# Layer three: the extra value row's product from rounded halves, as one product of 96 rows, in two column parts in the second sublayer

### Which function is being tuned?

```python
def _cross_attention(q_in, kv_in, wq, bq, wk, bk, wv, bv, wo, bo, bias_k, bias_v):
    qh = (q_in @ wq + bq).reshape(b, q_len, H, K)        # H, K = 16, 128
    kh = (kv_in @ wk + bk).reshape(b, t, H, K)
    vh = (kv_in @ wv + bv).reshape(b, t, H, K)
    kh = jnp.concatenate([kh, jnp.broadcast_to(bias_k, (b, 1, H, K))], axis=1)
    vh = jnp.concatenate([vh, jnp.broadcast_to(bias_v, (b, 1, H, K))], axis=1)
    logits = jnp.einsum('bqhk,bthk->bhqt', qh, kh) / scale
    weights = jax.nn.softmax(logits, axis=-1)
    ctx = jnp.einsum('bhqt,bthk->bqhk', weights, vh).reshape(b, q_len, H * K)
    return ctx @ wo + bo
x = res + _cross_attention(h, xf_1, ...)   # first sublayer (at = 0)
x = res + _cross_attention(h, xf_2, ...)   # second sublayer (at = 1)
```

### What does the change do?

The probabilities are kept in `pbs`, 96 columns wide: the rounded value in columns 0 to 15 and 64 to 79, the remainder in columns 32 to 47, zeros elsewhere. The product's other side is `BWs`, 96 rows: the rounded `BW` in rows 0 to 15 and 32 to 47, its remainder in rows 64 to 79. So one float32r product of 96 rows gives the three terms. `BWs` is made by one more float32 product, with the selection matrix `sel`, once for each sublayer. In the second sublayer the product is issued in two parts of 128 columns. The spare space of the layer is smaller by what the new tiles take.

```diff
-        pbT = self.ring("l2_pbT", 1, [H2, GB, S], F32, scope)
+        pbT = self.ring("l2_pbT", 1, [H3, GB, S], F32R, scope)        # H3 = 96
...
+        self.pbs, self.BWs, self.sel = sb("l2_pbs", [P, GB, H3], F32R), sb("l2_bws", [H3, D], F32R), sb("l2_sel", [H2, H3])
...
         def values(n):
             at, hg, g, h = items[n]
+            if hg == H2 // HG - 1 and h == HG - 1:
+                pl.emit("l2_pbs", at, g)
...
                     pl.free("l2_bw", at, hg)
+                    if last:
+                        pl.bank(proj, "l2_bws", at)
+                        pl.emit("l2_bws", at)
+                        pl.free("l2_bws", at)
...
-            e.activation(pt.t[:].rearrange("h b t -> h (b t)"), bk.t[0:H2, :], ACT.Copy).then_inc(bk.slot.empty, 1)
+            e.activation(pt.t[:].rearrange("h b t -> h (b t)"), bk.t[0:H3, :], ACT.Copy).then_inc(bk.slot.empty, 1)
... (VectorE, once, in l2_bw)
+                    e.tensor_scalar(self.pbs[:].rearrange("p b h -> p (b h)"), self.ident[:, 0:1].to_broadcast([P, GB * H3]), 0.0, None,
+                                    ALU.mult).then_inc(sem("dve.l2_pbs:z"), 1)
+                    e.memset(self.sel[:], 0.0).then_inc(sem("dve.l2_sel"), 1)
+                    q.wait_ge(sem("dve.l2_sel"), 1)
+                    for i in range(H3 // 32):
+                        e.tensor_copy(self.sel[:, 32 * i:32 * i + H2], self.ident[0:H2, 0:H2]).then_inc(sem("dve.l2_sel"), 1)
...
+                if at:
+                    q.wait_ge(*pl.event(("full", "l2_bws", at - 1)))
... (VectorE, new)
+        def l2_bws(at):
+            bk = use["l2_bws", at]
+            q.wait_ge(*pl.event(("full", "l2_bws", at)))
+            if at:
+                q.wait_ge(*pl.done("pe.l2_out_bias", at - 1, G - 1))
+            e.tensor_copy(self.BWs[:], bk.t[0:H3, 0:D]).then_inc(sem("dve.l2_bws:hi"), 1)
+            q.wait_ge(*pl.done("dve.l2_bws:hi", at))
+            e.tensor_tensor(self.BWs[64:H3, :], bk.t[64:H3, 0:D], f32(self.BWs[64:H3, :]), ALU.subtract).then_inc(bk.slot.empty, 1)
+        def l2_pbs(at, g):
+            n = self.items.index((at, H2 // HG - 1, g, HG - 1))
+            pb, last = self.pb[:, g * GB:(g + 1) * GB, :], (at, g - 1) if g else (at - 1, G - 1)
+            q.wait_ge(sem("dve.l2_pbs:z"), 1)
+            q.wait_ge(*pl.done("pool.l2_norm:b", n))
+            if last[0] >= 0:
+                q.wait_ge(*pl.event(("full", "l2_pbT", *last)))
+            e.tensor_copy(self.pbs[:, :, 0:H2], pb)
+            e.tensor_copy(self.pbs[:, :, 64:64 + H2], pb).then_inc(sem("dve.l2_pbs:hi"), 1)
+            q.wait_ge(*pl.done("dve.l2_pbs:hi", at, g))
+            e.tensor_tensor(self.pbs[:, :, 32:32 + H2], pb, f32(self.pbs[:, :, 0:H2]), ALU.subtract).then_inc(sem("dve.l2_pbs"), 1)
... (TensorE)
+        def l2_bws(at):
+            q.wait_ge(*pl.event(("empty", "l2_bw", at, H2 // HG - 1)))
+            q.wait_ge(sem("dve.l2_sel"), 1 + H3 // 32)
+            bk = fill("l2_bws", at)
+            e.matmul(bk.t[0:H3, 0:D], self.sel[:], self.BW[:], start=True, stop=True).then_inc(bk.slot.full, 1)
+
         def l2_pbT(at, g):
-            n = self.items.index((at, H2 // HG - 1, g, HG - 1))
-            q.wait_ge(*pl.done("pool.l2_norm:b", n))
+            q.wait_ge(*pl.done("dve.l2_pbs", at, g))
             bk = fill("l2_pbT", at, g)
             for b in range(GB):
-                ins = e.transpose(bk.t[0:H2, b * S:(b + 1) * S], self.pb[:, g * GB + b, :], self.ident[:])
+                ins = e.transpose(bk.t[0:H3, b * S:(b + 1) * S], f32(self.pbs[:, b, :]), self.ident[:])
...
-            pt = use["pbT", at, g].t
+            pt, parts = use["pbT", at, g].t, 2 if at else 1
             q.wait_ge(*pl.event(("empty", "l2_pbT", at, g)))
-            q.wait_ge(*pl.event(("empty", "l2_bw", at, H2 // HG - 1)))
+            q.wait_ge(*pl.event(("empty", "l2_bws", at)))
             for b in range(GB):
                 bk = use["side", ("l2", n), b // 2]
-                ins = e.matmul(bk.t[:, (b % 2) * D:(b % 2 + 1) * D], pt[:, b, :], self.BW[:], start=False, stop=True,
-                               skip_group_check=True)
+                for c in range(parts):
+                    lo = c * D // parts
+                    ins = e.matmul(bk.t[:, (b % 2) * D + lo:(b % 2) * D + lo + D // parts], pt[:, b, :],
+                                   self.BWs[:, lo:lo + D // parts], start=False, stop=True, skip_group_check=True)
```

More of the change, by code:

```diff
@@ L23 @@
 H2, K2 = 16, 128
+H3 = 96
 HG = 4
@@ L29 @@
 L1_RATE, L1_SLACK = (0.7, 0.85, 0.85, 0.85), 1
-L2_SLACK, L2_SPACE = 2, (230, 754)
+L2_SLACK, L2_SPACE = 2, (230, 18)
 L3_RATE, L3_SLACK = 2.1, 2
@@ L2206, in l2_bw @@
                 e.tensor_tensor(self.BW[:], self.BW[:], bk.t[0:H2, 0:D], ALU.add).then_inc(bk.slot.empty, 1)
+        def l2_bws(at):
[17 more added lines that the diff above has]
+            e.tensor_tensor(self.pbs[:, :, 32:32 + H2], pb, f32(self.pbs[:, :, 0:H2]), ALU.subtract).then_inc(sem("dve.l2_pbs"), 1)
         self.rms = 0
-        stages = dict(const=const, l1_const=l1_const, rows2=rows2, l1_max=l1_max, l1_shift=l1_shift,
+        stages = dict(const=const, l2_bws=l2_bws, l2_pbs=l2_pbs, l1_const=l1_const, rows2=rows2, l1_max=l1_max, l1_shift=l1_shift,
                       out32=out32, norm_tr=norm_tr, cols=cols, l0_loads=l0_loads, l0_project=l0_project, l0_scores=l0_scores, l0_values=l0_values, l0_out=l0_out, w_dve=w_dve,
@@ L2642, in tensor_program @@
                       l3_queries=l3_queries, l3_values=l3_values, l3_scores=l3_scores, l3_probs=l3_probs, l3_over=l3_over, l2_v=l2_v, l2_q=l2_q, l2_k=l2_k,
-                      l2_scores=l2_scores, l2_tr=l2_tr, l2_values=l2_values, l2_bw=l2_bw, l2_pbT=l2_pbT, l2_out=l2_out,
+                      l2_scores=l2_scores, l2_tr=l2_tr, l2_values=l2_values, l2_bw=l2_bw, l2_bws=l2_bws, l2_pbT=l2_pbT, l2_out=l2_out,
                       l2_out_bias=l2_out_bias, phase=lambda name: self.phase_start(q, e, name))
```

### What does the profiler show before the change?

How to read it: one execution, slowest core, us unless ns; L and a number is a source line. 1 busy time by engine, 2 the same in 40 slices (tenths; PEclk the granted TensorE clock), 3 DMA queues, 4 the chain that set the end, 5 groups by cost and what they waited for, 6 DMA issues and landing times.

```text
span 2171.1 us, 39280 instructions
## 1 busy us (share of the span) xinstructions
PE 1946.4 (90%) x16109; PEld 1652.6 (76%) x16109; DVE 1069.7 (49%) x1946; ACT 956.5 (44%) x2550; POOL 707.0 (33%) x819
## 2 busy tenths in 40 slices
PE   6788887898999999999999999999979778878698
PEld 5566665787888888888888888888867656756587
DVE  4444544544444444444454444445443577676743
ACT  4244333333444444443434444444434467666633
POOL 3222222402331413233233141323321267666500
PEclk9799998999999999999999999999999899999999
DMA  3000001100010100000001010000020000000000
GB/s 106 10 7 2 7 2 40 56 1 20 10 30 1 39 1 11 20 1 20 11 11 49 1 40 1 12 20 1 20 86 1 10 2 2 7 1 6 2 18 22
DMA packets 28035, 38.45 MB, mean 18 GB/s; under 512 B 1344, under 2 KB 19408, under 8 KB 27856
## 3 DMA queue, kind: packets, MB, share of 16 engines
q1 hardware_dynamic: 27856, 35.95, 5.3%
HBM read 33.84 MB, written 2.10 MB: 17 GB/s over the span
## 4 chain that ended last, share of the span: by engine, by line
PE 77%; DVE 10%; ACT 7%; issue 3%; POOL 2%; DMA 0%; ACTq 0%; SPq 0%; DVEq 0%; POOLq 0%
PE ps_high L195 40%; PE ps_four L195 7%; PE ps_four L2574 5%; PE ps_four L2594 5%; PE ps_four L2583 2%; PE ps_four L2378 2%; PE ps_high L2470 2%; PE ps_high L2361 1%; ACT l_pt L1709 1%; PE ps_four L2386 1%; PE ps_high L2399 1%; POOL l_sm L1563 1%; DVE l_sm L2126 1%; PE ps_four L2500 1%; PE ps_four L2510 1%
## 5 line engine op out<-in xcount | busy, mean ns | idle before, releaser
L1805 ACT ACTIVATE l_prob<-ps_four,l_mx 128x129 f32<-128x129 f32 x512 | 181.7, 368 | 571.9 <-DVE l_mx L2161 571.9
L1597 POOL TENSOR_TENSOR l_prob<-l_prob,l_mx 128x516 f32<-128x516 f32 x128 | 134.3, 1050 | 732.9 <-DVE l_mx L2168 732.9
L195 PE MATMUL ps_high<-ctxT,l_wk 128*128 128x512 f32 x768 | 214.8, 416 | 0.0
L195 PE MATMUL ps_high<-l_hT,l_wq 128*128 128x512 f32 x768 | 209.8, 408 | 0.0
L195 PEld LDWEIGHTS ps_high<-l_wo,l_ao 128*128 128x128 f32 x1536 | 196.2, 189 | 13.4 <-DVE l_ao L2180 3.1
L195 PE MATMUL ps_high<-l_wv,ctxT 128*128 128x512 f32 x768 | 203.6, 401 | 1.7 <-ACT l_qT L1786 1.4
L195 PE MATMUL ps_high<-l_wo,l_ao 128*128 128x256 f32 x1536 | 202.0, 281 | 1.7 <-DVE l_ao L2180 1.7
L1563 POOL TENSOR_TENSOR l_sm<-l_sm,l_mask 128x1024 f32<-128x1024 f32 x64 | 150.3, 2372 | 120.4 <-DVE l_sm L2126 120.4
L195 PEld LDWEIGHTS ps_high<-l_wv,ctxT 128*128 128x128 f32 x768 | 144.7, 192 | 44.2 <-ACT l_qT L1786 9.9
L195 PEld LDWEIGHTS ps_high<-ctxT,l_wk 128*128 128x128 f32 x768 | 138.8, 194 | 23.4
L2180 DVE SCALAR_TENSOR_TENSOR l_ao<-ps_four,columns,l_ao 128x512 fp32r<-128x512 f32 x128 | 96.1, 751 | 117.0 <-ACT l_ao L1815 117.0
(11 more groups left out here) (286 smaller groups left out, 3870.4 us busy)
## 6 DMA issues: line engine op xcount, KB each, us to landing
l_staging<-in_L_xattn_wv SPq DMA_DIRECT2D x8, 512.0 KB, 4.5
l_staging<-in_L_xattn_wk SPq DMA_DIRECT2D x8, 512.0 KB, 3.8
l_staging<-in_L_xattn_wq SPq DMA_DIRECT2D x8, 512.0 KB, 4.3
l_staging<-in_L_xattn_wo SPq DMA_DIRECT2D x8, 512.0 KB, 3.5
ctx_tok<-in_ctx SPq DMA_DIRECT2D x8, 256.0 KB, 3.0
x_tok<-in_x SPq DMA_DIRECT2D x4, 512.0 KB, 5.3
l_raw_w<-in_L_xattn_mlp_w SPq DMA_DIRECT2D x2, 1024.0 KB, 7.5
l_staging<-in_L_xattn_w_fc SPq DMA_DIRECT2D x4, 512.0 KB, 4.9
```

What stands on the lines that cost most here:

```text
L195: ins = e.matmul(out, a, b, start=start and i == 0, stop=stop and i == 2, skip_group_check=not check)
L1597: e.tensor_tensor(pr[:, :, 0:S + 1], pr[:, :, 0:S + 1], mx[:, 3, :].unsqueeze(2).to_broadcast([P, GB, S + 1]), ALU.mult).then_inc(sem("poo ...
L1805: ins = e.activation(pr.t[:, b, 0:S + 1], banks[b // 2].t[:, (b % 2) * (S + 2):(b % 2) * (S + 2) + S + 1], ACT.Exp, bias=mx[:, 1, b:b + 1] ...
```

### How fast was the old version?

| what | value |
|---|---|
| median of three runs | 2172.86 us |
| lowest, highest | 2169.15, 2173.68 us |
| the profiled execution's own time | 2172.8 us |
| span of the profiled execution | 2171.1 us |
| TensorE matmul busy | 1946.4 us (90%) |
| TensorE weight load busy | 1652.6 us (76%) |
| VectorE busy | 1069.7 us (49%) |
| ScalarE busy | 956.5 us (44%) |
| GpSimd busy | 707.0 us (33%) |

### What was predicted before the run?

TensorE was taken to bound layer three. Savings of 5.6 and 1.4 us against added costs of 1.1, 1.0, 1.4 and 0.9 gave -2.6 us: 2170.2 us predicted, range 2165.5 to 2175.

### Did it help?

The edit hardly moved the run time (-0.48%).

The changed kernel takes 2161.39 us, the median of six runs (2159.35 to 2164.41), against 2172.57 us for the kernel before, measured beside it in six (2169.15 to 2173.68). The ratio is 0.9952, with a 95% interval of 0.9942 to 0.9963: faster by 11.2 us, or by 8 to 12.6.

A forecast was written before the change was run, and what follows sets the result against it.

The forecast's parts named there:

- TensorE bounds the stretch, and its time is the kernel's: Layer three: TensorE is busy all 20.00 us from 925 to 945 us, so its microsecond is the kernel's; VectorE 10.07 us.
- The first sublayer saves 5.6 us: First sublayer's four groups: four rounded products replace eight float32 instructions, 1.99 to 0.54 us, 1.4 saved per group.
- The 128-column products of the second sublayer save 1.4 us: Second sublayer: 3.6 us saved if weight loads bind, nothing at about float32 time, held somewhat likelier; 1.4 counted.
- this case (3.6 us saved): Second sublayer: 128-column products keep the rounded rate, bound by weight loads near 0.13 us each, 1.05 per group; less likely.
- Transposes that load 96 columns of weights and not 16 cost 1.1 us more: Four transposes per group on TensorE: from 0.35 to 0.5 us at 0.13 a load, 1.1 us more in all.
- The extra product and the wait behind VectorE cost 2.4 us: Each sublayer: one float32 product, 0.5 us, and a wait for the l_bw addition, about 0.7; 1.0 plus 1.4 in all.
- The zeroing on VectorE ahead of the first products for the matrix `BW`: Ahead of the first l_dsel: zeroing and copies lengthen VectorE's path by about 0.9 us, once.
- VectorE's small copies per group: In each group: the small copies fit into VectorE's idle time, so no cost was counted.
- The way to the other side: 128-column products slower than float32, 3 us per wait behind an addition, bank order shifted: 2177 us; chance of slower 0.12.

### Why was the prediction wrong?

The kernel became 11.2 us faster, 2172.57 to 2161.39 us (ratio 0.9952, 0.9942 to 0.9963), and 2.6 us had been forecast. The main cause is that TensorE, which bounds this stretch, has 10.1 us less product to run: where the extra value row's contribution is added, eight float32 instructions of 256 columns took 1.92 us at each of eight places, and the rounded product takes 0.48 us at four and 0.85 us at the other four. With the product put back in float32 and all else kept, the kernel took 2170.92 us, the same as before within its interval (0.9992 to 1.0017). The added work gives back 3.1 us, which leaves 7.0; cheaper products just ahead of the changed one (1.51 us and not 1.61 at each of eight places) add 0.8, and most of the rest of the 11.2 us is granted clock, 3.4 us by the traces. The forecast's terms missed above all in two places: the price of the narrow products in the second sublayer, and the clock, which stood at nothing.

- **TensorE bounds the stretch, and its time is the kernel's.** Right. Shorter products moved what stands behind them forward: the stretch of layer three that holds seven of the eight places took 667.25 and 667.24 us in two traces of the changed kernel, 677.81 and 677.68 in two of the kernel before.
- **The first sublayer saves 5.6 us.** Right: 4 x 1.44 = 5.8 us. This was priced from the 256-column products of rounded operands in the same kernel. The Trainium skill's page "FP8 and Floating Point Precision", in its section "TensorE Precision Notes", says that a true FP32 product takes four passes through the array. The trace comes near it: on the same 96 rows the float32 form took 1.73 us and the rounded one 0.48 us, 3.6 times.
- **The 128-column products of the second sublayer save 1.4 us, since short ones may well run at the float32 time.** This step failed first. Eight take 0.85 us, 0.106 each, and not the 1.92 us of float32, and the saving is 4.3 us, 2.9 more than counted. The forecast had named this case (3.6 us saved) and held it the less likely, with no row for either. A column in them is still dearer than in a wide one: with one product of 256 columns there as well, the four groups were another 0.37 us shorter each.
- **Transposes that load 96 columns of weights and not 16 cost 1.1 us more.** Wrong: 0.35 us to the next start before and after. So nothing of this term appeared.
- **The extra product and the wait behind VectorE cost 2.4 us.** Right: 1.25 us at each of two places, 2.5 us. The zeroing on VectorE ahead of the first products for the matrix `BW` cost TensorE 0.6 us more waiting where 0.9 had been counted, and VectorE's small copies per group delayed nothing on TensorE that the trace shows.
- **Nothing was forecast of the clock.** This is the second missing term and the larger one, 3.4 us by the drops in the traces and about 4 by subtraction. It was put at nothing without a reason, and it carries the time out of the range: with the work alone, 7.0 to 7.8 us less, it would have been about 2165 us, near the lower end of 2165.5. In the kernel before, the clock fell from 2.4 to 1.2 GHz after three waits of 2.0 to 3.3 us near 1080, 1125 and 1517 us, in both of its traces (granted clock 0.79 over 8 us, 1.7 us lost each). In the changed kernel it fell after none of them, in both of its traces, though the first two waits are as long as before (the last is 2.06 us, before 2.67). One drop near 1604 us is new in it. The mean granted clock was 0.9652 over fourteen executions of the changed kernel and 0.9622 over twelve of the kernel before taken again; all 54 executions of the kernel before gave 0.9632, so the difference is 0.002 to 0.003 of 2165 us, 4 to 6 us. Timing alone can turn it: with 0.5 us of added work in each sublayer and nothing else, the three waits were as long as in the changed kernel (2.02, 3.28 and 2.07 us), yet all three drops came back and the kernel took 2167.33 us, where the changed kernel beside it took 2159.63. With the product back in float32 they were back as well. The Trainium skill's page "TensorE: Matmul & The Clock Gate", section "What's actually happening", says that a monitor sets the clock by how busy TensorE has been recently; the traces agree that drops follow waits, and show that the same wait, 3.29 us, can be followed by one or not.
- **The way to the other side** (slow short products, 3 us at each wait, a shifted order of banks) did not occur. Without the product that fills the new 96-row matrix, and without its bank, the kernel took 2160.03 us (2158.1 to 2163.9 by its interval), so no effect of the order of the banks shows.

The forecast's sums had slips that matter little: four products at 0.131 us are 0.53 us and not 0.54, narrow products at 1.05 us a group would save 3.8 us and not 3.6, and transposes at 0.13 us a load would cost 1.2 us more and not 1.1.

What stays open: what exactly decides, for a given wait, whether the clock falls. A shift of half a microsecond was enough to turn it. Open are also some 1.5 us in layer three: from the last products for `BW` in the first sublayer to the last transposes in the second, the work saved and three drops gone should make 12 us, and the traces show 10.6 and 10.4. And with the product in float32 the drops were seen in one trace only, while its runs spread from 2168.7 to 2180.7 us.

### What carries over to other kernels?

A small float32 product in a stretch bound by TensorE is worth rewriting as one rounded product with the terms stacked in its rows: 16 rows of 128 were used, and the three terms fit into 96 at a quarter of the time. Such a change also shifts every wait behind it, and with waits of two to three microseconds in TensorE's stream the clock may fall after others than before, by 1.6 to 1.7 us each here; so a gain or loss of 2 to 5 us is read together with the granted clock around each wait, before and after, and in two traces of each. A traced execution's own time is a poor guide to it: two of the changed kernel took 2160.24 and 2166.57 us with the same 667.2 us in layer three. Where the waits can be removed, that should be the sounder gain, since it would not depend on where they fall; no run here tried it.

### What did the runs show of the hardware that had not been expected?

- Products of rounded operands with 96 rows and 128 columns are far from the float32 price, but hardly cheaper than ones of 256 columns: 0.106 us each against 0.12. Split in two, a product costs 0.21 us and not 0.12.
- A float32 product of 16 rows by 256 columns is slower than one of 96 rows: 1.92 against 1.73 us for eight instructions, to the next start. The twelve products of rounded operands ahead of it take 1.61 us to the next start with the 16 rows behind them and 1.51 us with the 96, rounded or not.
- Four transposes take 0.35 us to the next start, with weights of 16 or of 96 columns.
- The drops of the clock in layer three repeat from execution to execution at the same waits, in two traces of each of two kernels, and half a microsecond of work ahead of a wait moves them. Waits of 2.0 us had a drop behind them or none, and so had waits of 3.3 us.
